# Node stages of a two-layer GNN kernel: a later wait, a moved preparation, and operands in PSUM

**Profiler page.** The page is one execution under the profiler, slowest core; times in us unless marked ns, Lnnn a source line. Parts: engine busy times, 40 slices in busy tenths (PEclk is TensorE's granted clock), DMA queues, the critical chain, the costliest instruction groups (busy, mean ns, idle before and its releaser), DMA issues.

```text
span 8421.7 us, 80135 instructions
## 1 busy us (share of the span) xinstructions
PE 5341.6 (63%) x15268; PEld 2661.0 (32%) x15268; DVE 3587.5 (43%) x4606; ACT 1767.1 (21%) x2866; POOL 6235.9 (74%) x6572
## 2 busy tenths in 40 slices
PE   6777777777777777777325555555555555555551
PEld 3333333333333333333212222222222222222220
DVE  5555555555555555555623333333333333333333
ACT  2111111111111111111112222222222222222220
POOL 2777777777777777777777777777777777777776
PEclk9655555555555555555555555555555555555555
DMA  2333333333333333333112222222222222222221
GB/s 75 92 92 92 92 93 92 93 92 93 92 92 92 92 92 92 92 92 93 49 51 79 79 79 79 79 79 80 79 79 79 79 79 79 79 79 79 79 79 50
DMA packets 475777, 695.67 MB, mean 83 GB/s; under 512 B 141072, under 2 KB 142764, under 8 KB 475504
## 3 DMA queue, kind: packets, MB, share of 16 engines
q1 hardware_dynamic: 265390, 480.09, 16.8%
q0 software_dynamic: 209792, 215.25, 12.2%
q10 hardware_dynamic: 578, 0.13, 0.0%
HBM read 373.74 MB, written 321.17 MB: 83 GB/s over the span
## 4 chain that ended last, share of the span: by engine, by line
POOL 62%; issue 26%; DMA 6%; PE 4%; DVE 1%; POOLq 1%; ACT 0%; ACTq 0%; DVEq 0%; SPq 0%
POOL got_sb L382 58%; DMA got_sb<-node_table,idx_sb 5%; PE psum L594 3%; POOL agg_sb L395 1%; POOL agg_sb L410 1%; POOL first_rows L403 1%; PE psum L574 0%; POOLq L191 0%; DVE idx_sb L820 0%; PE psum L563 0%; PE psum L590 0%; DVE msg_sb L837 0%; DMA b2n_row<-in_b2n 0%; POOLq L379 0%; DVE h_sb L751 0%
## 5 line engine op out<-in xcount | busy, mean ns | idle before, releaser
L382 POOL DMA_INDIRECT got_sb<-node_table,idx_sb x6256 | 5904.3, 944 | 2051.4 <-issue 1851.6
L594 PE MATMUL psum<-ident,got_sb 128*128 128x128 f32 x3128 | 870.2, 434 | 2026.0 <-DMA got_sb<-node_table,idx_sb 2026.0
L594 PEld LDWEIGHTS psum<-ident,got_sb 128*128 128x128 f32 x3128 | 559.5, 217 | 2703.1 <-issue 1372.2
L619 PE MATMUL psum<-hid_sb,W2e_sb 128*128 128x512 f32 x782 | 810.9, 1141 | 603.5 <-DVE hid_sb L763 603.5
L950 DVE TENSOR_TENSOR_SCAN first_sb<-psum,first_sb,eT_sb 128x512 f32<-128x512 f32 x390 | 500.1, 1282 | 1040.0 <-ACT eT_sb L522 1040.0
L594 PE MATMUL psum<-ident,run_sb 128*128 128x128 f32 x3128 | 829.1, 420 | 2.1 <-DVE run_sb L969 2.1
L957 DVE TENSOR_TENSOR hid_sb<-first_sb,psum 128x512 f32<-128x512 f32 x391 | 268.7, 687 | 1308.7 <-PE psum L594 1308.7
L615 PE MATMUL psum<-attr_sb,W1e_sb 64*128 64x512 f32 x782 | 808.8, 1136 | 5.0 <-DMA attr_sb<-in_attr_streams 5.0
L717 PE MATMUL psum<-act_sb,W_sb 128*128 128x512 f32 x782 | 748.6, 1061 | 0.1
L467 ACT ACTIVATE rows_sb<-psum 128x512 f32<-128x512 f32 x782 | 459.5, 588 | 1268.4 <-PE psum L594 1268.4
L528 ACT ACTIVATE act_sb<-hid_sb 128x512 f32<-128x512 f32 x391 | 246.0, 629 | 2135.3 <-DVE hid_sb L957 2135.3
(11 more groups left out here) (126 smaller groups left out, 3860.0 us busy)
## 6 DMA issues: line engine op xcount, KB each, us to landing
scan_rows<-rows_sb SPq DMA_DIRECT2D x782, 256.0 KB, 2.1
got_sb<-node_table,idx_sb POOLq DMA_INDIRECT x6256, 2.4
first_rows<-zeros SPq DMA_DIRECT2D x391, 256.0 KB
first_sb<-first_rows SPq DMA_DIRECT2D x391, 256.0 KB, 2.6
attr_sb<-in_attr_streams SPq DMA_DIRECT2D x391, 128.0 KB, 2.6
seg_sb<-same_row SPq DMA_DIRECT2D x1564, 1.0 KB
node_table<-agg_sb SPq DMA_DIRECT2D x10, 560.0 KB
agg_sb<-scan_rows,last_idx POOLq DMA_INDIRECT x200, 2.4
```

The source lines that it names most:

```text
L382: pool.indirect_dma_start(got_sb[k][:, (2 * j + s) * D:(2 * j + s + 1) * D], None, table, bass.IndirectOffsetOnAxis(ap=idx_sb[k][:, s * J ...
L594: last = pe.transpose(bank[b][:, j * P:(j + 1) * P], rows(j), ident[:, :])
L619: pe.matmul(bank[1][:, :], W2e_sb[:, :], hid_sb[:, :], start=True, stop=True).then_inc(e_mm, 1)
```

**Old kernel.**

| what | value |
|---|---|
| median of 3 runs | 8436.43 us (8435.91 to 8439.2) |
| the profiled execution's own time, and its span | 8423.74 us, 8421.7 us |
| busy share of the span: PE, DVE, ACT, POOL | 63%, 43%, 21%, 74% |
| chain that ended last, by engine: POOL, issue, DMA, PE, DVE | 62%, 26%, 6%, 4%, 1% |
| L382, the gathers of both layers | 6256 transfers, 5904.3 us busy, 944 ns mean |
| DMA in the first 25 us | 240 GB/s, 0.89 of the engines' time |
| node table stored, first gather of layer 0 issues | about 147 us, 148.34 us |
| L410, the 100 gathers of the end stage | 8270.85 us to about 8405 us |

**Task.**

```python
# h = relu(layernorm(x)); x = x + layer0(h); h = relu(layernorm(x)); x = x + layer1(h)
def layer0(h):
    x_t = mlp2(h, W1n, b1n, W2n, b2n)            # node table
    msgs = x_t[src] * mlp2(edge_attr, ...) * dp_scale
    out = h + segment_sum(msgs, dst) * res_w
    return layernorm(out) * gamma + beta
def layer1(h):
    f = concatenate([h[dst], h[src] - h[dst]])
    m = relu(f @ W1 + b1) @ W2 + b2
    out = segment_max(m, dst)
    return where(isfinite(out), out, 0)
```

**Patch.** In the first stage VectorE no longer waits for the node constants before its first norm, but before the first use of the bias row. The two pieces of `prepare` go from steps 2 and 3 to steps 5 and 6, behind the last norm, and the store of `same_row` goes ahead of the last chunk's table store. In the middle stage the statistics, `gamma`, `beta`, the seam row and the coefficients are kept in bank 6 of PSUM, VectorE reads them there, and ScalarE takes over the square of the norm. In the end stage the seam row and two columns of the plan are read from bank 7, and one clearing of `h_sb` stands ahead of layer 1 in place of five in the chunks.

```diff
--- before.py
+++ after.py
@@ -97,6 +97,12 @@
         plan = sb("plan", [P, 10, NC])
         ends_plan, starts_plan, in1_plan, any_plan, span_plan, coef_plan, low_plan, t0_plan, t1_plan, ones_plan = \
             [plan[:, i, :] for i in range(10)]
+        mid = bank[6][0:NP, :]
+        mid_sum, mid_sd, mid_seam = mid[:, 0:CH], mid[:, CH:2 * CH], mid[:, D:2 * D]
+        mid_gamma, mid_beta = mid[:, 2 * D:3 * D], mid[:, 3 * D:4 * D]
+        mid_coef = mid[:, 4 * D:4 * D + NC]
+        end = bank[7][0:NP, :]
+        end_seam, end_low, end_any = end[:, 0:D], end[:, D:D + NC], end[:, D + NC:D + 2 * NC]
         row_sum = sb("row_sum", [P, 1])
         before_sb = sb("before_sb", [P, 1])
         last_idx = sb("last_idx", [P, NC], I32)
@@ -165,6 +171,7 @@
         hot_ready, hist_mm, hist_added = sem("hot_ready"), sem("hist_mm"), sem("hist_added")
 
         plan_step, before_mm, before_ready = sem("plan_step"), sem("before_mm"), sem("before_ready")
+        mid_ready, end_ready = sem("mid_ready"), sem("end_ready")
         seam_in, seam1_in = sem("seam_in"), sem("seam1_in")
         ext_in, ext1_in = sems("ext_in", NCH), sems("ext1_in", NCH)
         n1_dve, n1_act = sem("n1_dve"), sem("n1_act")
@@ -202,7 +209,7 @@
 
         def over_c(row, n=CH):
 
-            return row[:, :].unsqueeze(1).broadcast_to((NP, n, D))
+            return row[0:NP, :].unsqueeze(1).broadcast_to((NP, n, D))
 
         def edge_order(ps):
 
@@ -259,9 +266,10 @@
             const(beta_row[:, :], beta.partition_broadcast(NP))
             const(scales[:, 0:1], res_w.partition_broadcast(NP))
             const(scales[:, 1:2], dp_scale.partition_broadcast(NP))
-            sp.wait_ge(prep_step, 2)
-            sp.dma_start(same_row.rearrange("(p c) -> p c", p=P), same_sb[:, :]).then_inc(same_stored, 16)
             for ch in range(NCH):
+                if ch == NCH - 1:
+                    sp.wait_ge(prep_step, 2)
+                    sp.dma_start(same_row.rearrange("(p c) -> p c", p=P), same_sb[:, :]).then_inc(same_stored, 16)
                 sp.wait_ge(n0_xt, (ch + 1) * GPC)
                 cols = slice(ch * CH * D, (ch + 1) * CH * D)
                 for a, b in ((0, 112), (112, NP)):
@@ -428,8 +436,17 @@
                 act.wait_ge(dve_sem, d0 + 5)
                 act.activation(stat_sd[:, :], stat_sum[:, :], ACT.Sqrt, bias=eps_sb[0:NP, :], scale=1.0 / D).then_inc(act_sem, 1)
 
-            def relu_chunk(ch, dve_sem, d0, act_sem):
-                act.wait_ge(dve_sem, d0 + 7)
+            def square_chunk(ch, d0):
+
+                act.wait_ge(n1_dve, d0 + 3)
+                act.activation(blocks(sq_sb, 0), blocks(h_sb, ch * CH), ACT.Square).then_inc(n1_act, 1)
+
+            def mid_deviation(d0):
+                act.wait_ge(n1_dve, d0 + 4)
+                act.activation(mid_sd, mid_sum, ACT.Sqrt, bias=eps_sb[0:NP, :], scale=1.0 / D).then_inc(n1_act, 1)
+
+            def relu_chunk(ch, dve_sem, d0, act_sem, normed=7):
+                act.wait_ge(dve_sem, d0 + normed)
                 act.activation(blocks(h_sb, ch * CH), blocks(h_sb, ch * CH), ACT.Relu).then_inc(act_sem, 1)
 
             def hT_copy(q, tp, mm, hT):
@@ -503,11 +520,13 @@
                         if q:
                             n1_source(q - 1)
                     if ch < NCH and g == 1:
-                        deviation(n1_dve, d0 + N1_LN0, n1_act)
+                        square_chunk(ch, d0 + N1_LN0)
+                        mid_deviation(d0 + N1_LN0)
                     if ch < NCH and g == 3:
-                        deviation(n1_dve, d0 + N1_LN1, n1_act)
+                        square_chunk(ch, d0 + N1_LN1)
+                        mid_deviation(d0 + N1_LN1)
                     if ch < NCH and g == 4:
-                        relu_chunk(ch, n1_dve, d0 + N1_LN1, n1_act)
+                        relu_chunk(ch, n1_dve, d0 + N1_LN1, n1_act, 6)
             n1_source(NG - 1)
             act.wait_ge(n1_span, 1)
             act.wait_ge(dve_ready, 4)
@@ -759,6 +778,23 @@
                 dve.wait_ge(dve_sem, D0 + 6)
                 V.tensor_tensor(hc, hc, over_d(stat_sd, 0), ALU.mult).then_inc(dve_sem, 1)
 
+            def mid_norm(ch, src_blocks, d0, a0, beside):
+
+                hc = blocks(h_sb, ch * CH)
+                D0, A0 = K1D * ch + d0, K1A * ch + a0
+                V.tensor_reduce(mid_sum, src_blocks, AX_X, ALU.add).then_inc(n1_dve, 1)
+                dve.wait_ge(n1_dve, D0 + 1)
+                V.tensor_scalar(mid_sum, mid_sum, 1.0 / D, None, ALU.mult).then_inc(n1_dve, 1)
+                dve.wait_ge(n1_dve, D0 + 2)
+                V.tensor_tensor(hc, src_blocks, over_d(mid_sum, 0), ALU.subtract).then_inc(n1_dve, 1)
+                beside()
+                dve.wait_ge(n1_act, A0 + 1)
+                V.tensor_reduce(mid_sum, blocks(sq_sb, 0), AX_X, ALU.add).then_inc(n1_dve, 1)
+                dve.wait_ge(n1_act, A0 + 2)
+                V.reciprocal(mid_sd, mid_sd).then_inc(n1_dve, 1)
+                dve.wait_ge(n1_dve, D0 + 5)
+                V.tensor_tensor(hc, hc, over_d(mid_sd, 0), ALU.mult).then_inc(n1_dve, 1)
+
             def leaky(t, ready):
                 V.scalar_tensor_tensor(t[:, :], t[:, :], SLOPE, t[:, :], ALU.mult, ALU.max).then_inc(ready, 1)
 
@@ -771,12 +807,12 @@
                 V.tensor_tensor(blocks(agg_sb, q * GB, GB), bank[6 + q % 2][0:NP, 0:GB * D].rearrange("p (c d) -> p c d", d=D),
                                 over_c(b2n_row, GB), ALU.add).then_inc(n0_xt, 1)
 
-            dve.wait_ge(node_const_in, 16 * N_NODE_CONSTS)
-
             def n0_group(step, g):
                 if step >= 2:
                     q = (step - 2) * GPC + g
                     n0_hidden(q)
+                    if q == 1:
+                        dve.wait_ge(node_const_in, 16 * N_NODE_CONSTS)
                     if q:
                         n0_rows(q - 1)
 
@@ -808,8 +844,8 @@
                     n0_group(step, 1)
                 for g in range(2, GPC):
                     n0_group(step, g)
-                    if g == 3 and step >= 2:
-                        prepare(step - 2)
+                    if g == 3 and step >= NCH:
+                        prepare(step - NCH)
             n0_rows(NG - 1)
             dve.wait_ge(n0_xt, NG)
             dve.wait_ge(pool_step, 6)
@@ -902,7 +938,13 @@
                 V.tensor_tensor(by_half(first_sb, q), products(q)[:, :, :, 0:D],
                                 b1_row[:, :].unsqueeze(1).unsqueeze(1).broadcast_to((NP, 2, 2, D)), ALU.add).then_inc(n1_first, 1)
 
+            dve.wait_ge(rows_ready, ST)
+            V.tensor_copy(mid_gamma, gamma_row[:, :]).then_inc(mid_ready, 1)
+            V.tensor_copy(mid_beta, beta_row[:, :]).then_inc(mid_ready, 1)
+            V.tensor_copy(mid_coef, coef_plan[0:NP, :]).then_inc(mid_ready, 1)
             dve.wait_ge(seam_in, 16)
+            V.tensor_copy(mid_seam, seam_row[:, :]).then_inc(mid_ready, 1)
+            dve.wait_ge(mid_ready, 4)
             for ch in range(NCH + 1):
                 if ch < NCH:
                     c0 = ch * CH
@@ -915,22 +957,22 @@
 
                     ag, hc, xc = blocks(agg_sb, c0), blocks(h_sb, c0), blocks(x_sb, c0)
 
-                    link(V.tensor_tensor(blocks(sq_sb, 0), over_d(span_plan, c0), over_c(seam_row), ALU.mult))
+                    link(V.tensor_tensor(blocks(sq_sb, 0), over_d(span_plan, c0), over_c(mid_seam), ALU.mult))
                     dve.wait_ge(ext_in[ch], CH * 16)
                     link(V.tensor_tensor(ag, ag, blocks(sq_sb, 0), ALU.add))
-                    link(V.tensor_tensor(ag, ag, over_d(coef_plan, c0), ALU.mult))
+                    link(V.tensor_tensor(ag, ag, over_d(mid_coef, c0), ALU.mult))
                     link(V.tensor_tensor(ag, ag, hc, ALU.add))
                     n1_group(ch, 0)
-                    norm_chunk(ch, ag, n1_dve, n1_act, K1D, N1_LN0, K1A, 0, lambda: n1_group(ch, 1))
-                    dve.wait_ge(n1_dve, K1D * ch + N1_LN0 + 7)
-                    n1_count[0] += 7
-                    link(V.tensor_tensor(hc, hc, over_c(gamma_row), ALU.mult))
+                    mid_norm(ch, ag, N1_LN0, 0, lambda: n1_group(ch, 1))
+                    dve.wait_ge(n1_dve, K1D * ch + N1_LN0 + 6)
+                    n1_count[0] += 6
+                    link(V.tensor_tensor(hc, hc, over_c(mid_gamma), ALU.mult))
                     n1_group(ch, 2)
-                    link(V.tensor_tensor(hc, hc, over_c(beta_row), ALU.add))
+                    link(V.tensor_tensor(hc, hc, over_c(mid_beta), ALU.add))
                     link(V.tensor_tensor(xc, xc, hc, ALU.add))
-                    norm_chunk(ch, xc, n1_dve, n1_act, K1D, N1_LN1, K1A, 1, lambda: n1_group(ch, 3))
+                    mid_norm(ch, xc, N1_LN1, 2, lambda: n1_group(ch, 3))
                     n1_group(ch, 4)
-                    n1_count[0] += 7
+                    n1_count[0] += 6
                     assert n1_count[0] == K1D * (ch + 1)
                 else:
```

(19 more changed lines are left out.)

**Forecast.** The prediction took VectorE, then TensorE, to bound the first stage and GpSimd's indirect transfers the middle and end stages. Terms of -11, -18 and -2 us sum to -31 us: 8405 us, between 8393 and 8418.

**Outcome.** The edit hardly moved the run time (-0.41%).

The changed kernel takes 8402.88 us (median of 6 runs, 8400.26 to 8404.04) against 8436.2 us (6 runs, 8434.92 to 8439.23): 33.3 us less, a ratio of 0.9959 with a 95% interval of 0.9946 to 0.9972.

A forecast was written before the change was run, and what follows sets the result against it.

The forecast's parts named there:

- the middle stage: Middle stage: 20 transfers take 30 us; of about 29 us of stretch over five chunks 11 us stay, so -18 us.
- What stretches a transfer: Middle stage: a transfer starting inside a VectorE operation with both operands in SBUF takes 2.14 us; inside a PSUM-reading scan, 0.94 us.
- three of twelve operations a chunk: Middle stage: holding operations that remain with operands in PSUM, apart, about 0.7 us each; 5 x 3 x 0.7 = 11 us stay.
- ScalarE's square: Middle stage: the square moved to ScalarE lengthens only VectorE's hidden chain; no size of its own given.
- The early start: First stage: VectorE starts with the first chunk of x near 6 us, not the bias at 19.14 us; about -13 us.
- The moved preparation: First stage: 9.55 us of preparation leaves step 3, about -6 us, and comes back in step 6, about +8 us.
- the third step: First stage, step 3: TensorE would have worked through some 3.5 us of the 9.55 us preparation, so it shortens by about 6.
- The end stage: End stage: 100 gathers take some 134 us against 124; most holding operations stay, so -2 us.

**Why the prediction was right.**

The main cause of the 33.3 us is in the middle stage: GpSimd's 200 indirect transfers set its length, never more than 0.32 us apart, and VectorE stretches them far less. The stage went from 281.8 to 261.1 us, and what its transfers took beyond their usual 0.94 us went from 29.9 to 8.6 us in sum. The rest is the first stage, -10.6 us, and the end stage, -2.3 us. The prediction said 8405 us; the time is 8402.88. The mechanism held in each stage; of the sizes, the middle stage's was off most, 20.7 us where 18 was forecast.

- **What stretches a transfer.** The prediction read off the trace that a transfer which starts inside a VectorE operation with both operands in SBUF is stretched, and one inside an operation that reads PSUM is not. For the second half it had one transfer, which started 0.23 us before the end of a scan; directly following operations, where a transfer starts about 0.41 us before the end, cost 0.28 us, so by an estimate from these numbers only about 0.1 us could have shown there. The later runs showed it on the same operations: the multiplication by the deviation takes 1.49 us with either place of its operand, and the transfer beside it takes 2.20 us with both operands in SBUF and 0.94 us with one in PSUM. With the operands put back into SBUF and nothing else changed, the stage took 285.0 us and its gain was gone. The Trainium skill, SBUF — State Buffer, Who interferes with whom, has this as a rule: a VectorE instruction with two SBUF inputs contends with a GpSimd instruction that reads SBUF, one with at most one SBUF input and outside the two-port modes does not, and a reduction never does on this chip. The trace agrees in all three if GpSimd's indirect transfer is taken for such a reading instruction: 2.20 us, 0.94 us, and 0.94 us under the reduction of x. No run tries apart what the transfer reads.
- **How much remains.** The prediction left three of twelve operations a chunk with both operands in SBUF at 0.7 us each, 11 us. Three remained, but of 13. They cost 8.6 us, 0.57 us each, and so the stage gained 20.7 us in place of 18.
- **What the square is worth.** The prediction counted the two squares a chunk among the operations that no longer read two operands from SBUF beside a transfer, but said in words that ScalarE's square only lengthens VectorE's hidden chain. That understates it: with the square put back on VectorE the stage took 271.5 us, so half of the stage's gain, 10.4 us, hangs on it. The place of the other operands alone gave the other 10.3 us (281.8 to 271.5). The prices are not additive: with the square on ScalarE and the other operands in SBUF, the stage was 3.2 us longer than before the change.
- **The early start.** The prediction took 13 us for VectorE's start with the first chunk of x in place of the bias. The first norm went from 19.16 to 6.42 us, 12.7 us; with the old wait put back alone the first gather issued 12.9 us later.
- **The moved preparation.** The prediction gave -6 us in the third step and +8 us at the end, a loss of 2. With the preparation alone put back among the norms the first gather of layer 0 issued 2.4 us sooner, 0.3 us of which came from x landing sooner in that execution, so the move is a loss of about 2 us. Its 9.55 us are in the chain in both places, but TensorE stood idle for 5.67 us of them among the norms, where it had another group's matmuls at hand, and for 7.64 us at the end.
- **The end stage.** -2 us was forecast and -2.3 us came (152.1 to 149.8) in the two traces that are compared. The nearness is partly luck: four variants of the changed kernel with the same code of this stage took 147.6 to 148.1 us, 4.0 to 4.5 us less than before. The prediction also took the 100 gathers before for some 134 us; from the start of the first to the end of the last they took 138.0 us, and 135.7 after the change. No variant tried the edits of this stage alone.
- **What was not in the sum.** In the profiled executions the two layers are 12.6 us longer after the change, since GpSimd's gathers took 946 ns there and 944 ns in the one of before. The layers' code is the same, and four variants of the changed kernel had 944 ns and layers of 3919.8 to 3921.2 us, so this belongs to the execution and not to the change. The kernel before took 8436.2 us in one set of runs and 8423.2 us in the other; whether the gathers' pace made that difference is not shown, and what sets the pace stays open.

**What to carry to other kernels.**

Where GpSimd's indirect transfers set the time, look for transfers longer than their usual length and at what VectorE runs when each starts: here an operation with both inputs in SBUF delayed them even though VectorE itself was off the chain. Two remedies worked, the small broadcast operand in a free PSUM bank and the operation moved to ScalarE. Neither should be priced by a count of operations: moving the square to ScalarE took 10.4 us off the stage once the other operands were in PSUM, and gave nothing while they were in SBUF. A piece of work that moves to the end of a pipelined stage should be checked against the last group's wait: TensorE lost 7.64 us to the preparation there and 5.67 us between the norms.

**What the hardware showed unexpectedly.**

What a VectorE operation with both operands in SBUF costs a transfer depends on when the transfer starts in it. The norm's multiplication by the deviation, 1.49 us long, stretched a transfer from 0.94 to 2.20 us when the transfer started 0.10 us into it, and to 1.10 us when it started 1.21 us into it; in both cases the transfer ended 0.8 us after the operation. An operation that directly follows such a one costs about 0.28 us, since the stretched transfer ends in its middle and the next one starts late in it. So eleven such operations a chunk stretched the transfers by 33.0 us, with the square on ScalarE and the operands in SBUF, and 13 by 29.9 us before the change: eight of ten multiplications by the deviation met their transfer late before the change, and none did in the other kernel. A square, which reads the same SBUF operand twice, stretches a transfer too (1.99 us against 0.94).

And the pace of GpSimd's gathers differed between executions of the same code, 946 ns against 944. Over 6256 transfers that was 11.8 us of busy time, more than a third of the change.
